# VectorE in place of GpSimd for two of the sixteen decayed products of a Mamba scan's warm half

**Profiler page.** The page is one execution under the profiler, slowest core; times in us unless marked ns, Lnnn a source line. Parts: engine busy times, 40 slices in busy tenths (PEclk is TensorE's granted clock), DMA queues, the critical chain, the costliest instruction groups (busy, mean ns, idle before and its releaser), DMA issues.

```text
span 198.4 us, 2267 instructions; the slowest of 8 cores (187.5 to 198.4 us)
## 1 busy us (share of the span) xinstructions
PE 157.2 (79%) x742; PEld 104.4 (53%) x742; DVE 165.0 (83%) x259; ACT 100.6 (51%) x189; POOL 109.5 (55%) x70
## 2 busy tenths in 40 slices
PE   4469998950499898999849968999984399999770
PEld 1134565310224343335434755989864299999660
DVE  4154799999578989999999999989995938999973
ACT  2125998702938796358991660466600005767400
POOL 1008509991896979998703460455490704666731
PEclk9999999998559999999985996699997855999996
DMA  6899910000000000000000000400000000240000
GB/s 132 134 307 332 279 27 0 5 0 0 2 0 0 0 0 3 0 0 0 0 0 0 0 5 28 187 0 3 0 0 0 0 2 0 85 133 0 26 3 26
DMA packets 5338, 8.53 MB, mean 43 GB/s; under 512 B 509, under 2 KB 1614, under 8 KB 5326
## 3 DMA queue, kind: packets, MB, share of 16 engines
q1 hardware_dynamic: 4816, 7.62, 12.7%
q10 hardware_dynamic: 510, 0.77, 2.6%
HBM read 8.11 MB, written 0.28 MB: 42 GB/s over the span
## 4 chain that ended last, share of the span: by engine, by line
PE 37%; DVE 27%; issue 14%; ACT 9%; POOL 5%; DMA 5%; POOLq 0%; SPq 0%; DVEq 0%
PE bank L1128 11%; DMA x_sb<-in_x_t 5%; PE A L1099 3%; DVE hidden_lo L930 3%; PE bank L1258 3%; DVE h L783 3%; ACT abar L558 3%; PE A L1036 3%; DVE abar L735 3%; POOL total L413 3%; POOL acc L389 2%; DVE h L724 2%; PE C L1165 2%; DVE abar L723 2%; DVE B L771 2%
## 5 line engine op out<-in xcount | busy, mean ns | idle before, releaser
L783 DVE TENSOR_TENSOR_SCAN h<-abar,carry,B 128x256 f32<-128x256 f32 x60 | 39.9, 728 | 5.3 <-ACT carry L575 4.3
L380 POOL TENSOR_TENSOR ef<-ef,u_w 128x1024 f32<-128x1024 f32 x15 | 35.6, 2405 | 8.0 <-ACT ef L548 8.0
L659 ACT ACTIVATE hidden<-C,vec 128x256 f32<-128x256 f32 x64 | 25.5, 473 | 23.6 <-PE C L1169 23.5
L1128 PE MATMUL bank<-ef,b_warm 128*2 128x256 f32 x128 | 31.7, 402 | 1.4 <-POOL ef L380 1.4
L558 ACT ACTIVATE abar<-dt_m,a_neg 128x512 f32<-128x512 f32 x30 | 20.4, 712 | 10.0 <-DVE dt_m L743 10.0
L1165 PE MATMUL C<-x1t_hi,w_lo 128*128 128x256 f32 x64 | 21.2, 331 | 0.3 <-ACT hidden L659 0.3
L1128 PEld LDWEIGHTS bank<-ef,b_warm 128*2 128x2 f32 x128 | 10.5, 88 | 19.7 <-issue 3.5
L771 DVE TENSOR_TENSOR B<-u_m,A 128x1024 f32<-128x1024 f32 x16 | 19.6, 1222 | 0.0
L1166 PE MATMUL C<-x1t_hi,w_hi 128*128 128x256 f32 x64 | 19.4, 303 | 0.0
L1169 PE MATMUL C<-x1t_lo,w_hi 128*128 128x256 f32 x64 | 19.3, 302 | 0.0
L354 POOL TENSOR_TENSOR w_lo<-hidden,w_hi 128x1024 fp32r<-128x1024 f32 x4 | 9.4, 2368 | 16.7 <-ACT w_hi L491 16.7
(11 more groups left out here) (224 smaller groups left out, 333.9 us busy)
## 6 DMA issues: line engine op xcount, KB each, us to landing
hidden<-in_w SPq DMA_DIRECT2D x4, 512.0 KB, 11.9
weight<-route_scratch SPq DMA_DIRECT2D x8, 256.0 KB, 4.0
x_sb<-in_x_t SPq DMA_DIRECT2D x2, 256.0 KB, 7.9
mats<-in_mats ACTq DMA_DIRECT2D x1, 384.0 KB, 10.9
w_in<-in_w_in SPq DMA_DIRECT2D x1, 256.0 KB, 3.2
hc_more<-in_taps ACTq DMA_DIRECT2D x1, 256.0 KB, 7.9
x<-in_x_tok SPq DMA_DIRECT2D x1, 256.0 KB, 17.7
out<-x SPq DMA_DIRECT2D x2, 128.0 KB, 1.8
```

What stands on the lines that cost most here:

```text
L380: pool.tensor_tensor(ef[s % EF_RING][:], ef[s % EF_RING][:], u_w[:], ALU.mult).then_inc(f_pool, 1)
L659: ins = act.activation(hidden[:, (2 * G + j) % HIDDEN, :], wide[G % 2][:, j * TC:(j + 1) * TC], ACT.Gelu_apprx_tanh, bias=b1[:, 2 * pair + ...
L783: ins = dve.tensor_tensor_scan(rows(h[n % RING][:])[:, j, i], rows(abar_of[n])[:, j, i], drive[:, j, i], carry[c][:, 2 * k + j, i:i + 1], ...
L1128: ins = pe.matmul(h0_rows_bank[k % 2], b_warm[:, t, s, :], ef[s % EF_RING][:, t, :], start=(s % 2 == 0 and t == TILES - 1), stop=(s % 2 == ...
```

**Old kernel.**

| | before |
|---|---|
| median of 3 runs | 200.34 us |
| the profiled execution's own time | 200.18 us |
| span of the slowest core (core 4) | 198.4 us |
| spans of the 8 cores | 187.5 to 198.4 us |
| busy: PE, VectorE (DVE), ScalarE (ACT), GpSimd (POOL) | 157.2, 165.0, 100.6, 109.5 us |
| the 15 full products `ef` by `u_w` on GpSimd | 35.6 us, 2405 ns each |
| a VectorE product of the same 128x1024 floats (`B<-u_m,A`) | 1222 ns |

**Reference program.**

```python
dt = jax.nn.softplus(dt_r @ W_dt.T + b_dt)
a_diag = -jnp.exp(A_log)                      # 16 states
def step(h, inp):
    dt_t, b_t, c_t, x_t = inp
    a_bar = jnp.exp(dt_t[:, :, None] * a_diag)
    h = a_bar * h + (dt_t * x_t)[:, :, None] * b_t[:, None, :]
    y = jnp.einsum('bds,bs->bd', h, c_t) + D * x_t
    return (h, y)
...
x = _layernorm(x + mamba(x))                  # x: 4 x 1024 x 128, 256 inner channels
x = _layernorm(x + experts(x))
```

**Modification.** The products of states 1 and 4 leave GpSimd's list. VectorE makes them in the same buffers: state 1 between `drive_in(0)` and `scan(0)`, state 4 between `drive_in(1)` and `scan(1)`. TensorE waits for a new semaphore `f_dve` ahead of those two states and for a lower count of `f_pool` ahead of the others. Nothing else in any engine's order changes.

```diff
+    F_ON_DVE = (1, 4)
...
             for s in range(1, NS):
+                if s in F_ON_DVE:
+                    continue
                 pool.wait_ge(e_ready, s + 2)
                 pool.tensor_tensor(ef[s % EF_RING][:], ef[s % EF_RING][:], u_w[:], ALU.mult).then_inc(f_pool, 1)
...
+            def decayed(s):
+                dve.wait_ge(u_w_ready, 2)
+                dve.wait_ge(e_ready, s + 2)
+                dve.tensor_tensor(ef[s % EF_RING][:], ef[s % EF_RING][:], u_w[:], ALU.mult).then_inc(f_dve, 1)
...
             for n in range(NP):
                 drive_in(n)
+                if n < len(F_ON_DVE):
+                    decayed(F_ON_DVE[n])
                 scan(n)
                 times_c(n)
...
-                    pe.wait_ge(f_pool, s + 2 if s > 0 else TILES // 2 - t // 2)
+                    if s in F_ON_DVE:
+                        pe.wait_ge(f_dve, F_ON_DVE.index(s) + 1)
+                    else:
+                        pe.wait_ge(f_pool, s + 2 - sum(m < s for m in F_ON_DVE) if s > 0 else TILES // 2 - t // 2)
                     ins = pe.matmul(h0_rows_bank[k % 2], b_warm[:, t, s, :], ef[s % EF_RING][:, t, :],
```

More of the change, by code:

```diff
@@ L225, in mamba_moe_half @@
         a_exp_ready, a_ready, later_ready = sem("a_exp_ready"), sem("a_ready"), sem("later_ready")
-        e_ready, f_pool, h0_ready = sem("e_ready"), sem("f_pool"), sem("h0_ready")
+        e_ready, f_pool, f_dve, h0_ready = sem("e_ready"), sem("f_pool"), sem("f_dve"), sem("h0_ready")
         carry_ready, carried = sem("carry_ready"), sem("carried")
```

**Estimate beforehand.** Bounds: the carry chain for the first two scans, then VectorE from about 66 us. First scan 2.2 us late, second 0.4 more, 0.4 given back: about 2.2 us, so 202.5 us, range 201.2 to 203.8.

**After the run.** New time over old: 1.0269, so slower.

With the change the kernel takes 204.84 us (median of 4 runs, 204.43 to 205.75) against 200.31 us before (4 runs, 198.87 to 200.8). The ratio is 1.0269 with a 95% interval of 1.0178 to 1.0359: slower by about 4.5 us, twice what was forecast and outside the stated range. Medians here are over all runs, while ratios leave out the executions in which the cores of one die run longer at a lower clock; the profiled execution with state 4 alone, further down, was such a slow one, so only its cores 0 to 3 are read.

The account below looks back on a forecast made before the run.

Parts of the forecast that it names:

- one product fewer lets it end about 2.3 us earlier: VectorE's softplus before the first scan: with one GpSimd product fewer it ends near 46.3 instead of 48.60 us.
- the first scan comes 2.2 us later: First scan: state 1's matmuls wait for VectorE's product and run at half clock, putting it at 55.3 against 53.09 us.
- 4.5 forecast: TensorE matmuls ahead of the first turn, at half clock: state 1 takes 3.0 us, the first half of state 2 1.5.
- the term of 0.4 us for state 4's product: Second scan: state 4's product behind the second drive makes it wait 2.7 us against 2.28, so 0.4 more.
- The 0.4 us to be given back in later waits: Later waits in the first chunk: they may give back 0.4 us of the delay.
- VectorE is full and makes up for nothing: From about 66 us: VectorE is the bound, busy 23.01 of 24 us, so a late scan is hardly made up for.
- the loss is carried to the end: Rest of the kernel: the full VectorE carries the delay of about 2.2 us to the end.
- The rival of the prediction: Full clock at state 1, shorter softplus paying for the rest, fewer later waits: 199.7 us; chance of over 0.3% faster 0.07.

**Why the prediction was wrong.**

The direction was right, the size was not: 202.5 us was forecast with a range to 203.8, and 204.84 was measured. The main cause of the measured outcome is the place of state 4's product. VectorE makes it behind the first scan, the product `hc` that follows each scan, and the second drive, the product ahead of the second scan. TensorE takes its matmuls in order, so it stands still for 3.92 us with state 4 at its head, and the turn of the second pair, whose carry the second scan needs, stands behind. During that wait its granted clock falls to 0.50, a second time. With both products on VectorE but state 4's ahead of the first scan, the kernel took 199.87 us, a ratio to before of 0.9993 (0.9936 to 1.0049), where the change has 1.0269; the list of products of VectorE and of GpSimd is the same in both.

Step by step:

- That GpSimd's product holds up the softplus on VectorE, and one product fewer lets it end about 2.3 us earlier, held in kind. From `a_neg`, the small VectorE operation ahead of that softplus, to its end (`dt_m`) it took 14.9 to 15.0 us on seven cores before and 10.3 to 12.9 after, a gain of 2.0 to 4.8 us. The Trainium skill, in "SBUF — State Buffer", section "Who interferes with whom", says that a VectorE instruction with two SBUF inputs contends with a GpSimd instruction that reads SBUF. The traces agree: a predicated copy that reads two SBUF tiles took 2.87 us beside GpSimd's product and 0.71 without, while the drive, with one input from PSUM, took 1.22 us in either case.
- That the first scan comes 2.2 us later was nearly right: on the seven cores it was 19.4 to 19.5 us after `a_neg` and became 21.7 to 22.6, about 2.9 later. On the slowest core TensorE waited 9.42 us for state 1's product and then needed 4.74 us for six matmuls, with the clock at 0.50 until 52 us, against 4.5 forecast.
- The step that failed is the term of 0.4 us for state 4's product. It set the second scan 2.7 us behind the second drive (product 1.2, two matmuls 0.9 at full clock, turn and carry 0.6), against the 2.28 us that the slowest core had waited there before. The path was right, since the second scan's carry comes only behind the product, by way of two matmuls, the turn and ScalarE's copy. Its length was not: on the slowest core it came to 3.97 us (from 59.62 to 63.59). The two matmuls took 1.86 us, since TensorE's new idle time had let the clock fall to 0.50. And on most cores the wait before was shorter than 2.28 us, so the new path cost them more. First to second scan took 9.0 us on every core, where on seven cores it had taken 6.1 to 7.3: 1.7 to 2.9 lost instead of 0.4.
- The prediction had no term for what follows. The next matmuls, the rest of state 4 to the first half of state 6, begin at the low clock too (16 records in 4.71 us, against 3.61 at full clock), ScalarE comes to `abar` late, and second to third scan, 5.1 us before, took 6.1 to 7.5. That is 1.0 to 2.4 us more. With filler matmuls in TensorE's two waits it was 5.1 again.
- The 0.4 us to be given back in later waits held: third to fourth scan went from 5.6 to 5.25 us. From there to the ninth scan both kernels take 25.6 us, as forecast: VectorE is full and makes up for nothing. In the mean over the cores 2.9, 2.4 and 1.8 us less 0.35 give the 6.7 us that the fourth scan came later.
- That the loss is carried to the end held on the slowest cores only. In the mean the stretch from the ninth scan to the end of the span was shorter after the change (99.5 us against 100.7), and the mean span rose by 5.5 us, not 6.7. That stretch is shorter on the cores where the clock, from 64 to 72 us behind the ninth scan, stayed at 1.00: 98.0 to 98.1 us there after the change, against 102.3 where it was 0.51.
- On the slowest cores the sum closes. The fourth scan came 42.66 us after `a_neg` against 37.40, 5.3 later; core 1 began 1.5 earlier than core 4 had before; the ninth to the sixteenth scan took 0.4 more and the end 0.2. 5.3 - 1.5 + 0.4 + 0.2 is 4.4, the difference of the two spans, with 4.5 measured in the medians. The 1.5 is the start of one core against another in single executions, and so in part chance.

The clock was a large part of the cost. With filler matmuls in TensorE's two waits it stayed at 1.00 on seven of the eight cores and the kernel took 201.82 us (ratio 1.0082) instead of 204.84 (1.0269). The fourth scan came 4.4 us earlier for it. The kernel before had half clock for a while in this part too, which by its one core without it cost about 1.6 us, so of the 6.7 us about 2.8 are the clock's and about 3.9 the waits'. That split is an estimate from single executions, that with filler having been the fastest of ten; no run has the filler in the kernel before. The Trainium skill, in "TensorE: Matmul & The Clock Gate", section "What's actually happening", has it that half rate is the state an idle array falls to and that activity releases it; the trace agrees: on the slowest core the clock stood at 1.00 up to 58 us and at 0.50 from 60 to 66, after an idle time that began at 57.07.

The rival of the prediction, full clock at state 1 and waits taken out later, did not come about: the clock at state 1 was 0.50, and ahead of the ninth scan no wait but the 0.35 us went away. With state 1 alone on VectorE the kernel took 202.37 us (ratio 1.0067), and with state 4 alone 201.93 (1.0066). The two together cost more than the sum: from `a_neg` to the fourth scan state 1 alone lost 2.6 us and state 4 alone 3.1 (read on the three of cores 0 to 3 whose first scan came at 19.4 to 19.5 us), together 6.7. That state 4 alone raises the median by only 1.8 us fits what its cores made up from the ninth scan to the end, 99.5 us against 100.7. The same sum gives 1.1 us for state 1 alone, where the median rose by 2.3, so it does not settle this.

**What to carry to other kernels.**

Before a piece of work is moved to another engine, look at what stands ahead of it in that engine's order, and what stands behind its consumer in the consumer's: a product that took 1.3 us instead of 2.4 was ready 6.3 us after the start of the first scan instead of ahead of it, and held an in-order TensorE and the turn behind it. Put such work into a wait that the engine has already (here 5.85 us ahead of the first scan): from there the two products together left the time as it was (ratio 0.9993, 0.9936 to 1.0049). Where the move opens a gap on TensorE, cost the matmuls behind the gap at the half clock, and look for a second gap after the first: here four records took 1.86 us instead of 1.02.

**What the runs showed of the hardware.**

- How long VectorE's softplus takes beside GpSimd's products varies from core to core with the same program. From `a_neg` to its end it was 10.3 us on three cores after the change and 12.2 to 12.9 on the others, and before the change already 10.1 on one core against 14.9 to 15.0 on seven. That this depends on which operations of VectorE fall beside GpSimd's is argued from the timelines, and no run isolates it.
- The moved product itself meets GpSimd. It took 1.22 us when it began ahead of GpSimd's next, 2.83 us on core 1 with state 1 alone, and 3.17 us on core 5 of the change, where GpSimd had begun 0.24 us earlier:

```profile
43.55 2.34 POOL L383 TENSOR_TENSOR ef<-ef,u_w 128x1024 f32<-128x1024 f32 x1 [2.01 <-ACT ef L551]
43.79 3.17 DVE L770 TENSOR_TENSOR ef<-ef,u_w 128x1024 f32<-128x1024 f32 x1
```

- On such cores the earlier softplus bought nothing: the first scan came 22.5 us after `a_neg`, no sooner than on the others.
